# Embedding and turning of the batch two ahead moved to earlier units, with products that nobody reads on TensorE

**Profiler page.** The page is one execution under the profiler, slowest core; times in us unless marked ns, Lnnn a source line. Parts: engine busy times, 40 slices in busy tenths (PEclk is TensorE's granted clock), DMA queues, the critical chain, the costliest instruction groups (busy, mean ns, idle before and its releaser), DMA issues.

```text
span 4465.9 us, 63744 instructions
## 1 busy us (share of the span) xinstructions
PE 3663.0 (82%) x16165; PEld 2106.4 (47%) x16165; DVE 3843.5 (86%) x3768; ACT 3359.9 (75%) x6023; POOL 3744.8 (84%) x2786
## 2 busy tenths in 40 slices
PE   3688888888888888888888888888888888888876
PEld 2344544544444444444544444444545444444544
DVE  6689889889888888889889888889889888888886
ACT  1677777777777777777777787777777777777774
POOL 2788888888888888888888888888888888888884
PEclk9688888888888888888888888888888888888887
DMA  2332332332332332333332323323323323323320
GB/s 61 125 102 98 124 101 98 124 102 97 124 102 97 124 101 97 124 98 101 124 100 99 124 96 103 124 95 104 124 94 105 124 94 105 124 88 110 118 85 26
DMA packets 187983, 464.56 MB, mean 104 GB/s; under 512 B 23701, under 2 KB 97236, under 8 KB 187952
## 3 DMA queue, kind: packets, MB, share of 16 engines
q1 hardware_dynamic: 182352, 463.54, 31.5%
q0 software_dynamic: 5600, 0.67, 0.1%
HBM read 388.14 MB, written 82.18 MB: 105 GB/s over the span
## 4 chain that ended last, share of the span: by engine, by line
PE 41%; ACT 20%; DVE 18%; issue 15%; POOL 3%; DMA 3%; DVEq 0%; ACTq 0%; SPq 0%; POOLq 0%
PE work L802 18%; DVE states L995 11%; PE y_ps L789 9%; ACT states L636 9%; PE y_ps L824 3%; DVE big L1005 3%; PE work L809 2%; PE work L816 2%; PE y_ps L788 2%; POOL big L539 2%; PE work L859 2%; ACT xn L643 2%; ACT L740 2%; DVE stats L985 1%; DVE res L1028 1%
## 5 line engine op out<-in xcount | busy, mean ns | idle before, releaser
L995 DVE TENSOR_TENSOR_SCAN states<-states,big 128x972 f32<-128x972 f32 x1024 | 2235.9, 2183 | 426.2 <-ACT states L636 396.3
L539 POOL TENSOR_TENSOR big<-big,bcr 128x972 f32<-128x972 f32 x1024 | 2295.6, 2259 | 304.1 <-DMA big<-u_blocks 262.2
L636 ACT ACTIVATE states<-big,A 128x324 f32<-128x324 f32 x3072 | 1462.8, 523 | 298.3 <-DVE big L1005 296.0
L789 PE MATMUL y_ps<-big,fold 128*32 128x324 f32 x6144 | 999.6, 507 | 322.3 <-DVE big L1005 322.3
L1005 DVE TENSOR_TENSOR big<-states,bcr 128x972 f32<-128x972 f32 x1024 | 1192.7, 1165 | 80.4
L802 PE MATMUL work<-xT,w_in 96*128 96x324 f32 x1536 | 663.8, 584 | 190.9 <-ACT xz L652 189.8
L802 PEld LDWEIGHTS work<-xT,w_in 96*128 96x128 f32 x1536 | 355.1, 246 | 500.7 <-ACT xz L652 226.1
L789 PEld LDWEIGHTS y_ps<-big,fold 128*32 128x32 f32 x6144 | 190.1, 114 | 840.8 <-DVE big L1005 469.5
L802 PE MATMUL work<-x2T,w 96*128 96x324 f32 x1536 | 491.3, 464 | 0.6 <-ACT x2T L671 0.6
L802 PEld LDWEIGHTS work<-x2T,w 96*128 96x128 f32 x1536 | 290.9, 200 | 223.2 <-issue 130.4
L658 ACT ACTIVATE gT<-work,b 128x324 f32<-128x324 f32 x384 | 203.6, 530 | 252.2 <-PE work L802 245.4
(11 more groups left out here) (129 smaller groups left out, 4487.0 us busy)
## 6 DMA issues: line engine op xcount, KB each, us to landing
big<-dt_blocks SPq DMA_DIRECT2D x256, 486.0 KB, 5.3
big<-u_blocks SPq DMA_DIRECT2D x256, 486.0 KB, 4.9
bcr<-bc_rows SPq DMA_DIRECT2D x128, 648.0 KB, 5.0
img<-img_dram SPq DMA_DIRECT2D x64, 588.0 KB, 3.7
u_blocks<-u SPq DMA_DIRECT2D x192, 162.0 KB
dt_blocks<-dt SPq DMA_DIRECT2D x192, 161.5 KB
out_dram<-obuf SPq DMA_DIRECT2D x64, 147.0 KB
out_dram<-obuf SPq DMA_DIRECT2D x64, 96.0 KB
```

Of the source, the lines that this page charges most:

```text
L539: nc.gpsimd.tensor_tensor(rows3(dBx[:, r, :]), rows3(u_rep[:, chunk, :]), bcr[:, b.par, 0, q, None, :].broadcast_to([P, ROWS, NTOK]), ALU. ...
L636: last = nc.scalar.activation(states[:, buf, t], dt_rep[:, chunk, t], ACT.Exp, scale=A[:, e, q:q + 1])
L789: last = nc.tensor.matmul(y[BLOCK * i:BLOCK * i + BLOCK, :], fold[:], prod[:, j % PRODS, r * NTOK:(r + 1) * NTOK], start=False, stop=(q == ...
L995: nc.vector.tensor_tensor_scan(states[:, buf, 0:UNIT], states[:, buf, 0:UNIT], dBx[:, j % DRIVES, :], 0.0, ALU.mult, ALU.add).then_inc(sca ...
```

**Timings so far.**

| | before |
|---|---|
| time, median of 3 runs (lowest to highest) | 4470.2 us (4469.96 to 4474.91) |
| the profiled execution's own time | 4467.65 us |
| its span | 4465.9 us |
| TensorE (PE) busy | 3663.0 us, 82% |
| VectorE (DVE) busy | 3843.5 us, 86% |
| ScalarE (ACT) busy | 3359.9 us, 75% |
| GpSimd (POOL) busy | 3744.8 us, 84% |
| DVE scan: idle before it, for the decays of ACT | 426.2 us, 396.3 us of it |
| mean granted clock of TensorE | 0.835 of full |

**Reference program.**

```python
h = concat([conv_patches(x) + conv_b + pos, where(match, emb[pred], 0)], axis=1)   # 64 x 324 x 192
xn = layernorm(h)
xp, z = split(xn @ W_in)                        # 384 each
xp = silu(xp)
x_dbl = xp @ W_x                                # 48 | 16 | 16
dt = softplus(x_dbl[..., :48] @ W_dt + b_dt)
dA, dBx = exp(dt * A), (dt * xp) * B            # per channel and state (384 x 16)
s_t = dA_t * s_(t-1) + dBx_t ;  y_t = sum_n s_t * C_t
y = (y + D_skip * xp) * silu(z)
h = h + layernorm(xn + y @ W_out) * gamma + beta
out = h + gelu(layernorm(h) @ W0.T + b0) @ W1.T + b1
```

**Patch.** The embedding of the batch two ahead (convolution P, sums and statistics on DVE, copy of the text row on POOL) moves up from units 5 to 7 to units 4 and 5, its normalising to unit 6 and its transposes T from unit 10 to unit 7. The Z products of the next batch move one unit back. ACT's copy-out of M0 and M1 goes behind the decay of the same loop pass, that of M2 from unit 13 to 14; TensorE issues M2 behind G's products. TensorE gets products `ident x ident` into the bank about to be used, in units 2 (six), 7 and 8 (four each). SyncE writes u to DRAM ahead of its reads of dt.

```diff
--- before.py
+++ after.py
@@ -27,7 +27,7 @@
 FRONT = {"P": 1, "T": 2, "M": 3}
 AHEAD = {"X": 1, "D": 3, "Z": 3}
 BEHIND = {"O1": 1, "U": 2, "F": 6, "G1": 1}
-ORDER = ["X0", "O1", "D0", "D1", "D2", "Z0", "Z1", "P0", "Z2", "U0", "U1", "F0", "F1", "F2", "F3", "T0", "T1", "F4", "F5",
+ORDER = ["X0", "O1", "D0", "D1", "D2", "P0", "Z0", "Z1", "Z2", "T0", "T1", "U0", "U1", "F0", "F1", "F2", "F3", "F4", "F5",
          "M0", "M1", "M2", "G1"]
 WORK = 2
 
@@ -426,17 +426,17 @@
                     wait_sp(dt_done, a.count(1, 1))
                     for k in range(KD):
                         sp.dma_start(blocks(dt_d, k, 1), dt[:, k, 1:NTOK]).then_inc(dt_saved[k], 16)
-                    for chunk in range(2):
-
-                        wait_sp(dt_saved[chunk], a.count(16, 16))
-                        wait_sp(dA_done, b.count(UNITS, QUADS * (chunk + 1)))
-                        sp.dma_start(dt_rep[:, chunk, :], all_states(dt_d, chunk)).then_inc(dt_in[chunk], 16)
-                    wait_sp(dt_saved[2], a.count(16, 16))
                     for chunk in range(CHUNKS):
                         wait_sp(u_in[chunk], b.count(16, 16))
                     wait_sp(u_done, a.count(1, 1))
                     for k in range(KD):
                         sp.dma_start(blocks(u_d, k, 0), u[:, k, :]).then_inc(u_saved[k], 16)
+                    for chunk in range(2):
+
+                        wait_sp(dt_saved[chunk], a.count(16, 16))
+                        wait_sp(dA_done, b.count(UNITS, QUADS * (chunk + 1)))
+                        sp.dma_start(dt_rep[:, chunk, :], all_states(dt_d, chunk)).then_inc(dt_in[chunk], 16)
+                    wait_sp(dt_saved[2], a.count(16, 16))
                     for chunk in range(2):
                         wait_sp(u_saved[chunk], a.count(16, 16))
                         wait_sp(dBx_done, b.count(UNITS, QUADS * (chunk + 1)))
@@ -574,28 +574,27 @@
                         nc.gpsimd.tensor_tensor(h_post[:, b.par], h[:, b.par], beta[:, None, :].broadcast_to([P, 3, C]),
                                                 ALU.add).then_inc(h_posted, 1)
                         nc.gpsimd.tensor_copy(x_post[:], xn[:, b.par]).then_inc(x_posted, 1)
+                    if j == 4 and s.front:
+                        wait_alone(pool, emb_in, f.count(16, 16))
+                        wait_alone(pool, h_posted, b.count(1, 1))
+                        nc.gpsimd.tensor_copy(h[:, f.par, 2, :], txt_emb[:]).then_inc(txt_copied, 1)
                     if j == 4 and s.behind:
                         wait_alone(pool, mixed_done, c.count(3, 3))
                         nc.gpsimd.tensor_tensor(xn2[:], xn2[:], gamma[:, None, :].broadcast_to([P, 3, C]), ALU.mult)\
                             .then_inc(scaled, 1)
                         wait_alone(pool, scaled, c.count(1, 1))
                         nc.gpsimd.tensor_tensor(res[:], xn2[:], h_post[:, c.par], ALU.add).then_inc(h2_done, 1)
-                    if j == 5 and s.front:
-                        wait_alone(pool, emb_in, f.count(16, 16))
-                        wait_alone(pool, h_posted, b.count(1, 1))
-                        nc.gpsimd.tensor_copy(h[:, f.par, 2, :], txt_emb[:]).then_inc(txt_copied, 1)
                     if j == 5 and s.ahead:
 
                         wait_alone(pool, sp_act, a.count(4, 3))
                         nc.gpsimd.tensor_tensor(corr[:], th[:, 0:KD], corr[:], ALU.subtract).then_inc(sp_fix, 1)
+                    if j == 6 and s.front:
+                        norm(f, 0)
                     if j == 6 and s.behind:
                         norm(c, 2)
-                    if j == 6 and s.ahead:
+                    if j == 7 and s.ahead:
                         wait_alone(pool, sp_fix, a.count(2, 1))
                         nc.gpsimd.tensor_tensor(corr[:], relu[:], corr[:], ALU.add).then_inc(sp_fix, 1)
-                    if j == 7 and s.front:
-                        norm(f, 0)
-                    if j == 7 and s.ahead:
                         wait_alone(pool, sp_act, a.count(4, 4))
                         wait_alone(pool, sp_fix, a.count(2, 2))
                         nc.gpsimd.tensor_tensor(dt[:], dt[:], corr[:], ALU.add).then_inc(dt_done, 1)
@@ -690,23 +689,19 @@
                     if j == 3 and s.ahead:
                         logits(1)
                         logits(2)
-                    if j == 4 and s.ahead:
+                    if j == 5 and s.ahead:
                         if s.behind:
                             act.wait_ge(y_read, c.count(KD, KD))
                         gates(a, "Z", KD, (0, 1))
                     if j == 6 and s.ahead:
                         gates(a, "Z", KD, (2,))
+                    if j == 7 and s.front:
+                        turned("T", xT)
                     if j == 8 and s.behind:
                         turned("U", x2T)
                     if j in (9, 10, 11) and s.behind:
                         hidden((2 * j - 18, 2 * j - 17))
-                    if j == 10 and s.front:
-                        turned("T", xT)
-                    if j == 12 and s.front:
-                        if s.scan:
-                            act.wait_ge(fold_done, s.batch.count(UNITS, 2 * QUADS + 1))
-                        gates(f, "M", 0, (0, 1))
-                    if j == 13 and s.front:
+                    if j == 14 and s.front:
                         gates(f, "M", 0, (2,))
 
                     decay_of(j + DECAYS)
@@ -727,11 +722,15 @@
                         wait(act, u_done, a.count(1, 0))
                         nc.scalar.activation(dt[:], th[:, KD:2 * KD], ACT.Ln).then_inc(sp_act, 1)
                         nc.scalar.preload_act_table_set("exp_and_others")
-                    if j == 8 and s.front:
+                    if j == 6 and s.front:
                         wait(act, x_posted, s.batch.count(1, 1))
                         normalise(f, 0, h[:, f.par], xn[:, f.par], xn_done)
                     if j == 7 and s.behind:
                         normalise(c, 2, res, xn2, xn2_done)
+                    if j == 12 and s.front:
+                        if s.scan:
+                            act.wait_ge(fold_done, s.batch.count(UNITS, 2 * QUADS + 1))
+                        gates(f, "M", 0, (0, 1))
                     if j == 11 and s.behind:
                         nc.scalar.preload_act_table_set("gelu_apprx_tanh_and_others")
                         wait_drained(act, s, "F4")
@@ -794,6 +793,11 @@
             def step(s):
                 f, a, c = s.batch.plus(2), s.batch.plus(1), s.batch.plus(-1)
 
+                def fill(bank, n):
+
+                    for _ in range(n):
+                        nc.tensor.matmul(bank[:, 0:P], ident[:], ident[:], start=True, stop=True)
+
                 def project(item, names, weights, x, first=0):
                     for m in names:
                         bank, full = begin(s, f"{item}{m}")
@@ -844,13 +848,12 @@
                         bank, full = begin(s, "O1")
                         to_tokens((2,), bank, yz, w_out, KD).then_inc(full, 1)
                     if j == 2 and s.ahead:
+                        fill(begin(s, "D0")[0], 6)
                         pe.wait_ge(rows_done, a.count(1, 1))
                         logits((0,))
                     if j == 3 and s.ahead:
                         logits((1, 2))
-                    if j == 4 and s.ahead:
-                        project("Z", (0, 1), w_in, xT, KD)
-                    if j == 5 and s.front:
+                    if j == 4 and s.front:
                         pe.wait_ge(img_in[f.par], f.plus(2).pair_count(16))
                         bank, full = begin(s, "P0")
                         for t in range(2):
@@ -859,9 +862,16 @@
                                 last = nc.tensor.matmul(bank[:, t * C:(t + 1) * C], img[:, f.par, t0:t0 + P],
                                                         convw[:, k, :], start=(k == 0), stop=(k == KT - 1))
                         last.then_inc(full, 1)
+                    if j == 5 and s.ahead:
+                        project("Z", (0, 1), w_in, xT, KD)
                     if j == 6 and s.ahead:
                         project("Z", (2,), w_in, xT, KD)
+                    if j == 7 and s.front:
+                        fill(begin(s, "T0")[0], 4)
+                        pe.wait_ge(xn_done, f.count(3, 3))
+                        turn("T", xn[:, f.par])
                     if j == 8 and s.behind:
+                        fill(begin(s, "U0")[0], 4)
                         pe.wait_ge(xn2_done, c.count(3, 3))
                         turn("U", xn2)
                     if j == 9 and s.behind:
@@ -869,21 +879,18 @@
                         wait_drained(pe, s, "U1")
                     if j in (9, 10, 11) and s.behind:
                         project("F", (2 * j - 18, 2 * j - 17), w0, x2T)
-                    if j == 10 and s.front:
-                        pe.wait_ge(xn_done, f.count(3, 3))
```

(14 more changed lines are left out.)

**After the run.** Run time went up by 1.4%.

The change makes the kernel slower: 4536.35 us (median of 4 runs, 4535.57 to 4536.95) against 4472.56 us before (median of 4), a ratio of 1.0143 with a 95% interval of 1.0125 to 1.016. The profiled execution took 4536.95 us, its span is 4535.2 us. A step, measured between two sums of the mixing on VectorE, took 66.5 to 67.8 us before (67.1 on average) and takes 68.25 to 68.28 us after, about 1.2 us more.

A forecast was written before the change was run, and what follows sets the result against it. VectorE, 86% busy, was taken to bound the 67.1 us step. Terms of 1.2 + 0.8 + 0.8 less 0.9 gave 1.9 us a step, about 120 us over 64 batches: 4470 to 4350 us, 8 in 10 between 4285 and 4440.

The forecast's parts named there:

- late Z products: Input products holding decay 6 leave the path, winning most of the scan's 1.39 us wait, about 1.2 us a step.
- feed-forward products: Ahead of these products on TensorE, about 0.8 us a step won by filling its pause with unread products and transposes.
- copy of M: ScalarE's 0.77 us of copying ahead of a decay, for which the scan waits 2.46 us, leaves the path: about 0.8 us.
- turning of T in unit 7: ScalarE now waits in unit 7 for these transposes, between normalising and decay 9: about 0.9 us a step added.
- TensorE's second pause: Pause of two to three us before half clock; unread products and unit 7's transposes should fill it, winning about 0.8 us.
- The way to end slower that was named: Clock still falls; half-clock unread products, transpose waits delay decays 9, 10 by 1.5 us/step: about 4515 us (slower: chance 0.11).

**Why the prediction was wrong.**

Forecast were 4350 us and a gain of 1.9 us a step; measured were 4536.35 us and a loss of about 1.2 us a step. (A step handles one batch in 16 units; a decay is what ScalarE writes for the scan of a unit. Z and M are input products, D the products for dt, T and U transposes, all on TensorE. Unread products are those that nobody reads.)

The step that failed is a term that the sum does not have: the convolution of the embedding, moved up a unit into the stretch behind TensorE's first pause, stands in it at nothing and without a reason. The prediction took the late Z products out of that stretch and counted their wait as won. That wait did go: the scan of unit 6 waited 1.08 us a step for it before and waits for nothing after. But the products were slow because TensorE's clock was at half there, and the change did not take the half clock away. It put the convolution into it. The convolution took 4.17 us before in most steps and takes 6.56 us after, and VectorE, which is the engine that sets the pace, waits 2.4 us in each step for it. Over the kernel VectorE's wait in front of the embedding's sum rose from 36.8 to 181.6 us. That is the main cause of the measured outcome. It is shown by one run: with nothing but eight more unread products ahead of the convolution (ten instead of six in unit 2, four in unit 3), TensorE's pauses there shrank from 1.34 to about 0.6 us, the clock stayed at full, the convolution took 4.17 us, the embedding's wait fell to 62.2 us, and the kernel took 4392.8 us instead of 4536.4. With all unread products left out the convolution took 5.46 us and the embedding waited 1.3 us a step, which is in line with it.

The clock needed a second thing to cost this much. VectorE's sum moved up two units and the convolution only one. The slack of about 2 us that lay between them before, in two steps of three, was gone, and what the convolution took longer became waiting. No run leaves the sum later with the convolution early, so what each of the two moves costs alone is not shown.

The Trainium skill, in TensorE: Matmul & The Clock Gate, section What's actually happening, says that a hardware block sets the clock "based on how busy the PE has been recently". The trace agrees in kind: 1.00 in the busy stretch from 2477 to 2483 us, 0.50 behind the two pauses of 1.34 us.

The sum, term by term, against VectorE's waits a step, each the mean of steps 5 to 60 of the two profiled executions:

| term | forecast, us a step | measured, us a step |
|---|---|---|
| late Z products, scan of unit 6 | -1.2 | -1.1 (1.08 to 0) |
| feed-forward products, scans of units 11 and 12 | -0.8 | -1.2 (2.29 to 1.08) |
| copy of M, scan of unit 14 | -0.8 | -1.1 (2.46 to 1.39) |
| turning of T in unit 7, gating of y and scan of unit 10 | +0.9 | +1.6 (0 to 0.57 and 1.06) |
| scan of unit 8 | none | +0.5 (0.52 to 0.98) |
| convolution, embedding's sum | none | +2.4 (0.02 to 2.41) |
| sum | -1.9 | +1.1; the step itself grew by 1.2 |

That the unread products and T in unit 7 should fill TensorE's second pause came out in size, but not in its way: the pause was not filled. TensorE pauses 3.87 us between the four products of unit 7 and the turning of T, since ScalarE's normalising comes that late, and T, the next four products and U all ran at half clock. The feed-forward products behind them had full clock again. Without any unread product the scan of unit 11 waited 2.10 us instead of 1.08; but the products of the change brought nothing as a whole: without any of them the changed kernel took 4540.6 us. Those of unit 2 kept the clock up for the D products (1.35 us, 2.53 without) and so moved the low stretch onto most of the convolution (6.56 us, 5.46 without).

ScalarE's copying of M was to stand behind a decay instead of ahead of it, and the term for it was right. With M's new order and the early write of u, without the rest of the change, the scan behind the copy waited 1.80 us instead of 2.46, 0.66 us where 0.77 were forecast, and the kernel took 4388.6 us against 4470.1, 1.3 us a step. The further 0.4 us of the changed kernel go with T's leaving unit 10: with T turned there again the wait was 1.80 us.

The term for the turning of T in unit 7 was too small. ScalarE does wait for T as forecast (0.86 us), but its copying of T, 0.98 us, now stands ahead of decay 9 as well, and the folding of y stands behind T on TensorE. VectorE lost 1.6 us a step by these, in the gating of y and in unit 10. With T in unit 10 the waits in the gating of y and in unit 10 were gone. The wait of unit 8 was not: it was 0.98 us with T in either unit. ScalarE's softplus work stands there between decays 7 and 8, without a pause, and VectorE's embedding work, which used to fill that time, now lies in unit 5; this is read from the trace, and no run tests it. T's place can't be judged by itself: with T turned in unit 10 again the changed kernel took 4537.5 us, as the scans of units 11, 12 and 14 gave back what was won (together 2.5 us a step more); with T there and the clock held up ahead of the convolution it took 4489.5 us, 97 us more than with T in unit 7. TensorE then paused 2.62 and 1.70 us in units 7 and 8, and its clock was at half for U.

The way to end slower that was named, low clock all the same with 4515 us, had the clock right and its cost at T and U nearly so: 1.5 us a step were named and 1.6 measured. It did not have the convolution, which has 24 products on VectorE's path. Without that row the table adds up to a gain of 1.3 us a step.

What stays open: the kernel with all parts but the move took 4332.3 us, the whole change with the clock held up ahead of the convolution 4392.8 us. The 60 us between them are the move's as well. Of VectorE's idle times, the embedding's wait (35.2 us without the move, 62.2 with), the gating of y (0.7, 30.1) and the scan's wait (272.6, 295.2) account for 79 us of more waiting, and the wait of the statistics for GpSimd's sum gives back 26.5 (39.4, 12.9). Within the scan's wait, unit 8 went from 0.28 to 0.97 us a step, unit 10 from 0 to 0.72 and unit 14 from 0.48 to 1.39, while unit 6 lost its 0.90 and unit 12 its 0.92. No run parts them further.

**What to carry to other kernels.**

Before work is moved on an engine whose clock depends on its own pauses, mark the low-clock stretches on the timeline and ask what will stand in them after the move: here 24 products with the pacing engine right behind them took the place of 8. Look also at the slack between a producer and its reader: a move of both by different distances uses it up. Filler work pays where it keeps the clock up through the work that matters: six products in unit 2 only delayed the fall of the clock, ten there and four in unit 3 took 143.5 us off. And take a bundle apart: the move cost 204 us, and the other parts together brought about 145 us (4332.3 against 4477.1 for the kernel before on the same chip).

**What was not expected of the hardware.**

Two pauses of 1.34 us, with 2.1 us of products between them, stood ahead of the fall of the clock in the changed kernel (0.69 in the window from 2468 to 2471 us, then 0.50), where before the change one pause of 2.9 us stood ahead of it. Pauses of 0.58 and 0.63 us at the same place left it at 1.00, and so did, earlier in the changed kernel's step, pauses of 0.80 and 1.49 us with 2.6 us of products between them (1.00 from 2457 to 2466 us). And a higher mean clock did not go with a shorter time: 0.892 at 4536 us, 0.835 at 4470 us, 0.868 at 4389 us.
